# Two gate ratios made ahead of the last tiles' sends, and expert pads spread over eight row reads

## The diff under test

It has two parts, and no instruction is added to or taken from GpSimd, VectorE, ScalarE or TensorE. The first moves `ratio_pool(B)` ahead of the send of tile 27 and `ratio_pool(B + 2)` ahead of the send of tile 29, the result of block 4 behind it. For this `pool_step` yields ahead of each tile of `LAST_SENDS`: `go(steps[B], 3)` stops behind `rstd` and `go(steps[B + 1], 4)` behind the send of tile 28. The second part writes the pads one by one, each behind the read of one of the blocks 18 to 25, each with a wait for the counted ends of its own.

```diff
@@ sync @@
             for c in range(PADS_AT):
                 read_rows(sp, 0, c)
-            send_pads(sp, range(E))
             for c in range(PADS_AT, EARLY):
                 read_rows(sp, 0, c)
+                if c - PADS_AT < E:
+                    send_pads(sp, (c - PADS_AT,))
@@ pool_step @@
                 if not own and isinstance(h, int) and c in LAST_SENDS:
-
-                    route_pool(h, c, LAST_SENDS[c])
+                    for tile in LAST_SENDS[c]:
+                        yield
+                        route_pool(h, c, [tile])
@@ gpsimd @@
             expert_pool(0, 1, None)
             expert_pool(0, 2, None)
+            go(steps[B], 3)
+            ratio_pool(B)
             go(steps[B], ALL)
-            ratio_pool(B)
             expert_pool(0, 3, None)
             expert_pool(0, 4, None)
+            go(steps[B + 1], 4)
+            ratio_pool(B + 2)
             go(steps[B + 1], ALL)
             expert_pool(0, 5, None)
-            ratio_pool(B + 2)
             for c in (6, 7, 8):
```

## What the kernel has to compute

```python
x = x + attn(layernorm(x), w_qkv, w_out)           # 16 heads of 8, window 32
x = x + xattn(layernorm(x), ctx, Wq..bo, causal)   # window 16
# the experts, on y = layernorm(x):
probs = softmax(y @ gate_w)                        # 8 experts
topw, topi = top_k(probs, 2);  topw = topw / topw.sum(-1)
out = sum_e combine[e] * (gelu(y @ w1[e]) @ w2[e])
x = x + out
```

## The kernel as it stood

| | |
|---|---|
| median of three runs | 538.19 us (537.45 to 541.25) |
| profiled execution, device time | 542.84 us |
| its span, first to last instruction | 540.7 us |
| TensorE busy | 480.3 us, 89% of the span |
| VectorE busy | 364.2 us, 67% |
| ScalarE busy | 358.1 us, 66% |
| GpSimd busy | 307.0 us, 57% |
| mean granted TensorE clock | 0.977 |

### One profiled run, no edit

How to read it: one execution, slowest core, us unless ns; L and a number is a source line. 1 busy time by engine, 2 the same in 40 slices (tenths; PEclk the granted TensorE clock), 3 DMA queues, 4 the chain that set the end, 5 groups by cost and what they waited for, 6 DMA issues and landing times.

```text
span 540.7 us, 30596 instructions
## 1 busy us (share of the span) xinstructions
PE 480.3 (89%) x11885; PEld 398.4 (74%) x11885; DVE 364.2 (67%) x1271; ACT 358.1 (66%) x1051; POOL 307.0 (57%) x415
## 2 busy tenths in 40 slices
PE   3579999999998889889999999888888799999991
PEld 2357677777776666767777777666887799999991
DVE  5456788888887635657787777886656444454863
ACT  3347687777777667668888888778654356665551
POOL 2434454454454534366777777676777545555662
PEclk9999999999999989889999999999999899999997
DMA  8312111111111000001101011112123322227273
GB/s 238 84 43 62 40 59 49 49 58 54 44 57 50 21 13 13 14 27 40 38 30 45 30 39 37 34 46 61 43 76 94 82 72 71 69 71 264 64 204 108
DMA packets 40969, 35.08 MB, mean 65 GB/s; under 512 B 6445, under 2 KB 37295, under 8 KB 40896
## 3 DMA queue, kind: packets, MB, share of 16 engines
q1 hardware_dynamic: 35712, 24.69, 16.0%
q0 software_dynamic: 4320, 8.53, 4.8%
q10 hardware_dynamic: 864, 0.86, 0.6%
HBM read 18.63 MB, written 11.68 MB: 56 GB/s over the span
## 4 chain that ended last, share of the span: by engine, by line
PE 73%; issue 8%; DVE 7%; DMA 4%; POOL 3%; SPq 2%; ACT 2%; DVEq 1%; POOLq 0%; ACTq 0%
PE p_probsT L632 11%; PE p_scores L1228 8%; PE p_att_bank L622 8%; PE p_scores L515 7%; PE p_scores L560 5%; PE p_qk L1237 4%; PE p_probsT L1237 4%; PE p_v_bank L585 4%; PE p_scores L508 4%; PE p_att_bank L570 3%; PE p_qk L527 3%; PE p_qk L536 2%; PE p_v_bank L601 2%; DMA got<-sent_rows 2%; PE p_att_bank L939 2%
## 5 line engine op out<-in xcount | busy, mean ns | idle before, releaser
L761 POOL TENSOR_TENSOR k_heads<-qk,consts 128x512 f32<-128x512 f32 x64 | 66.8, 1044 | 96.4 <-DVE qk L823 58.7
L1296 POOL DMA_INDIRECT expert_results<-weighted,result_at x71 | 74.1, 1044 | 52.0 <-ACT weighted L1262 39.1
L659 ACT COPY probsT<-p_probsT 128x512 f32<-128x512 f32 x128 | 75.4, 589 | 23.9 <-PE p_probsT L632 23.7
L862 DVE TENSOR_REDUCE shift<-p_scores 128x8 bf16<-128x512 f32 (+1 forms) x128 | 73.9, 618 | 21.7 <-PE p_scores L515 21.1
L632 PE MATMUL p_probsT<-consts,probs 128*128 128x128 f32 x512 | 80.9, 282 | 0.5 <-ACT probsT L659 0.2
L1228 PE MATMUL p_scores<-gotT,w_now 128*128 128x128 f32 x568 | 76.8, 279 | 4.8 <-issue 2.6
L665 ACT ACTIVATE probs<-p_scores 128x512 f32<-128x512 f32 x128 | 77.8, 608 | 0.8 <-PE p_scores L560 0.7
L1007 POOL DMA_INDIRECT sent_rows<-row,slot_u x64 | 65.5, 1023 | 16.6 <-issue 14.9
L1228 PEld LDWEIGHTS p_scores<-gotT,w_now 128*128 128x128 f32 x568 | 69.7, 193 | 6.4 <-ACT gotT L1254 3.3
L718 ACT COPY values<-p_v_bank 32x128 f32<-32x128 f32 x256 | 68.5, 267 | 2.2
L632 PEld LDWEIGHTS p_probsT<-consts,probs 128*128 128x128 f32 x512 | 60.0, 144 | 6.8 <-ACT probsT L659 6.1
(11 more groups left out here) (160 smaller groups left out, 970.3 us busy)
## 6 DMA issues: line engine op xcount, KB each, us to landing
got<-sent_rows SPq DMA_DIRECT2D x71, 66.0 KB, 1.9
swapped<-raw SPq DMA_DIRECT2D x64, 64.0 KB, 1.9
w<-w_in SPq DMA_DIRECT2D x32, 128.0 KB, 2.3
back<-expert_results SPq DMA_DIRECT2D x7, 512.0 KB, 5.7
ctxT<-ctxT_in SPq DMA_DIRECT2D x32, 64.0 KB, 2.0
x<-x_in SPq DMA_DIRECT2D x4, 448.0 KB, 9.2
out<-x SPq DMA_DIRECT2D x7, 256.0 KB
expert_results<-weighted,result_at POOLq DMA_INDIRECT x71, 2.3
```

The lines of the kernel that those rows point to most:

```text
L659: nc.scalar.copy(probsT[:, 4 * half:4 * half + 4, :], p_probsT[:, :].rearrange("p (m q) -> p m q", q=P)).then_inc(s_pT, 1)
L761: nc.gpsimd.tensor_tensor(k_heads[:, :, BLK:], qk[:, 1:2, :].to_broadcast([P, G, P]), cv(C_HEAD, G).unsqueeze(2).to_broadcast([P, G, P]), ...
L862: nc.vector.tensor_reduce(shift[:, half * 8:half * 8 + 8], p_scores[:, half * 8:half * 8 + 8, low:WIN], AX.X, ALU.max).then_inc(s_max, 1)
L1296: nc.gpsimd.indirect_dma_start(out=results, out_offset=bass.IndirectOffsetOnAxis(ap=result_at[:, slot:slot + 1], axis=0), in_=weighted[:, ...
```

## On the chip

Faster: a run takes 1.1% less time than it did.

The changed kernel took 533.13 us (531.8 to 535.08, four runs) where the kernel before took 538.73 (537.45 to 541.25, four runs): a ratio of 0.9893 with an interval of 0.9845 to 0.9942, or 5.8 us less. Two later comparisons on other occasions gave 0.9872 (0.9825 to 0.9919) and 0.9882 (0.9827 to 0.9937). The mean of the three, 0.9882, is 6.3 us. A gain in microseconds is what the ratio takes off the median of the kernel before in the same comparison. The medians are of all runs, the ratios of undisturbed ones only, which leaves out one run of 1026 us in e6 and one of 1372 us in e8.

A forecast was written before the change was run, and what follows sets the result against it. TensorE, with 73% of the chain, was taken as the bound, so only its standstills and slow stretches counted. Ratios 3.15, pads 2.75 and clock 1.4 sum to 7.3 us: from 538.19 to 530.9, overall range 529.0 to 535.3.

The forecast's parts named there:

- rival 2: Another wait of VectorE replaces its second ratio wait; ratios give 0.9 us instead of 3.15, time 533.2; chance 0.08.
- The three causes: TensorE's gaps: 1.16 and 2.11 us before blocks 7 and 11 from late ratios, 2.79 before block 18's transpose from pads.
- First ratio: Ratio of tiles 28 and 29 ends at 391.7; VectorE gains 1.33 us, TensorE 0.87 at block 7.
- `gotT` at 396.14 ends last: TensorE starts at about 396.25: At block 7, ScalarE's copy rather than the weights becomes the last input; start at 396.25 instead of 397.12.
- Second ratio: Ratio of tiles 30 and 31 ends at 401.0 instead of 404.74; VectorE gains 3.5 us, block 11 starts 3.15 earlier.
- Pads: Spread over reads 18 to 25, they end the 2.79 us wait; pairs take 2.27 us, slack over 5, 2.75 more gained.
- Is a read slowed by the pad before it?: In SyncE's queue, a pad is through within its 1.08 us, so reads land after about 1.9 us as before.
- The clock: TensorE's low clock from 424 to 426 us is not granted without the gap; 1.4 us taken, bounds 0 to 1.5.
- The late reads (1): Pads still hold the reads of block 18 or the seven after; only 3.15 us gained, time 535.0; chance 0.11.
- the slower kernel (5): Read and pad pairs in SyncE's queue take over 3.9 us; about 542, losing from 3.4 us a pair; chance 0.03.
- GpSimd's backlog (3): GpSimd becomes the bound from 389 to 423 us; its 3 us slack is used up, time 534; chance 0.05.
- Nothing was given back later (4): The rival: the gain is lost at the read-backs ahead of block 57 in SyncE's queue, time about 538; chance 0.04.

The follow-up runs named there:

- e6: Changed kernel with only the ratio of tiles 28 and 29 moved, pads spread; the ratio of tiles 30 and 31 stays: 539.22 us, 0.9954 of the kernel before.
- e8: Changed kernel with eight extra powers on GpSimd ahead of the result of block 9: 535.35 us, 0.9899 of the kernel before.
- e1: Kernel before with both ratios moved, pads still in one bunch ahead of the read of block 18: 537.59 us, 0.9942 of the kernel before.
- e2: Kernel before with only the pads spread over eight row reads, both ratios where they were: 537.17 us, 0.9952 of the kernel before.
- e5: Changed kernel with all eight pads in one bunch behind the read of block 25: 539.15 us, 0.9972 of the kernel before.
- e4: Changed kernel with each pad written four times, three of them to rows nothing reads: 544.05 us, 1.0072 of the kernel before.
- e7: Changed kernel with only the ratio of tiles 30 and 31 moved, pads spread; the ratio of tiles 28 and 29 stays: 535.7 us, 0.9925 of the kernel before.

## Review

### Why the prediction was right, and where it was off

It forecast 530.9 us in a range of 529.0 to 535.3, and 533.1 was measured. That is inside the overall range but half a microsecond above the forecast's own, 529.3 to 532.6, and beside the 533.2 of rival 2, which the profile rules out: block 11 came 3.44 us sooner, not 0.9. The mechanism is what the profile confirms. By its own steps:

**The three causes** were right. Each gap went with the part that was named for it: the first two with the ratios (e1), the third with the pads (e2), and only with them. The signs came as well: shifted by the 2.42 us of the load, the two ratios ended at 391.75 and 401.09 where 391.7 and 401.0 were predicted, and the clock was 1.00 from 410 to 440 us.

**First ratio: sized too low.** The step "`gotT` at 396.14 ends last: TensorE starts at about 396.25" failed. Block 7 came 19.41 - 18.24 = 1.17 us sooner, not 0.87. The copy in the earlier trace rows, called there the one that block 7 needs, was that of block 8: the kernel transposes two blocks ahead, so the copy for block 7 had ended a block earlier, at 394.24. Only the weights held block 7, before as after, where they were copied by 393.42 and TensorE began at 393.53. The copy of `gotT` for block 7 before, and the copy of its weights after:

```profile
393.97 0.27 ACT L1254 COPY gotT<-p_scores 128x128 f32<-128x128 f32 x1 [0.41 <-PE p_scores L1243]
```

```profile
392.87 0.55 DVE L1276 COPY w_now<-w 128x512 f32 x1 [0.57 <-PE p_scores L1230]
```

I had noticed that the profile's row named the wrong releaser and then used the same row again as a bound.

**Second ratio: right.** 3.15 us were predicted for block 11 and 3.44 measured (29.54 - 26.10), the difference being the first step's. That its gain passes through VectorE's late table was right as well: 3.46 at block 11 and 3.60 at block 17 in e1. What the sum did not say is that the first ratio's 0.87 is worth nothing without the second (e6).

**Pads.** Read 18 was predicted to land 5.9 us ahead of need. It was issued at 406.4, landed some 1.9 us later, at 408.3, and was wanted for its transpose at 413.7, so 5.4 us ahead. The eight pairs took 2.27 to 2.78 us, 2.27 predicted. Block 17 was predicted 5.9 us sooner in all, and counted from the load it was 6.07.

**Is a read slowed by the pad before it?** No: the landings of the 71 reads have the same median, 1.9 us, with spread pads and with four times as many, and in the stretch of the pads they were 2.0 and 1.8. The one read from which the prediction drew this did not show it, since it was issued 0.84 us after the last pad's issue had ended. The Trainium skill's rule of rings consumed in order ("DMA: Bandwidth & Descriptors", "Queues, rings and completion order") does not show in the time here.

**The clock.** 1.5 us in the profile, 1.4 taken. From block 17 to 20 it was 7.95 us before and 6.58 after, 1.37 less. The low clock returned with the gaps of 2.70, 2.21 and 3.26 us in e1, e5 and e6. But the length of the gap alone does not decide it: behind 2.11 us it came in e2 and not before, and in e4 it came behind 2.12 us and not behind 2.47. The Trainium skill ("TensorE: Matmul & The Clock Gate", "Part 1: The HAM clock gate"), as the prediction quoted it, says that the moment of the change differs from run to run. These profiles agree with that as far as they go: behind the same gap of 2.11 us the change came in one and not in the other.

**The median.** The stage gave 7.4 us in the profile where 7.3 were predicted, and the runs 5.8, 6.9 and 6.3, each with 2.5 to 3 either way. Of the miss of 2.2 us in the absolute time, 0.5 is the start (538.19 was a median of three runs, with the fourth it is 538.73) and 1.7 is the gain between the medians, 5.6 instead of 7.3. That shortfall is within the interval. Whether the runs' mean gain of 6.3 is truly a microsecond below the profile's 7.4 stays open; runs in which the kernel before had no low clock in this stretch would do it, and the stretch can only be seen in profiled runs, of which the kernel before has one.

**The rivals.** The late reads (1) and the slower kernel (5) have the right mechanism but the wrong size for the pads as they are; e4 shows them come true at 3.7 us a pair, beyond the predicted point of 3.4. The takeover by another wait (2) did not come. GpSimd's backlog (3) costs ScalarE its time and TensorE little of it (e8: 2.62 and 0.32 us). Nothing was given back later (4): from block 20 to the end the kernel before took 109.9 us and the changed one 109.7.

### What to carry to other kernels

When one engine's queue delivers two small results in turn to another engine, move both ahead of the bulk work together: the first move alone only lengthens the next wait (e6: 0 us, e7: 2.1, both: 3.4). Requests that nobody waits for soon belong one by one between those that somebody does: a queue may be closed for no longer than its requests run ahead, and what counted here is the issuing time of each request: four times the pads cost queue time (e4), and the reads landed as fast. Before a row is used as a bound, check by the code which block it works on, and compare kernels from a common mark inside the span, here the load of a table: for the changed kernel it turned a scatter of 2.4 us into hundredths for the starts of the blocks and 0.23 us for the end.

### What the runs showed of the hardware

The low clock level came after gaps of TensorE of 2.11 us (e2), 2.12 (e4), 2.21 (e5), 2.70 (e1), 2.79 (before) and 3.26 (e6). It did not come after a gap of 2.11 us in the kernel before, in the same place as in e2, nor after one of 2.47 us in e4. A transfer to a fixed address took SyncE 0.47 us (three in 1.40), one whose address is loaded first 1.08 (eight in 8.65). GpSimd's power of 128 x 2 elements took 0.68 us in a row of eight (5.45 us) where the single ones of the changed kernel took 0.86 and 0.84. An indirect transfer took about 1.0 us plus 0.3 between two.
